# Second attention, wide heads: value matmuls of two successive key blocks issued in one run

## The chip, the cores and the metric

One Trainium2 chip, one core of it. The metric is the device time of one execution of the whole program in microseconds (us); lower is better. Three executions of the kernel before took 4496.97, 4497.19 and 4498.85 us, median 4497.19 us.

## The reference

Sixteen images of 128 channels by 32 by 32 pixels pass through four layers: (a) self-attention with 8 heads of 16 channels and a residual; (b) a whitening and coloring transform that needs the covariance of all images; (c) a group norm, a spatial gate and a second attention, followed by a feed-forward part and another norm; (d) a small attention with one head of 128 channels. The change lies in the second attention of layer (c). There every image has three groups of heads: two groups of four heads with 16 channels each ("standard", kind S), and one group of two heads with 64 channels each (kind D, the "wide" ones):

```
sc = einsum('bqd,bkd->bqk', qm, km) / sqrt(64)
parts.append(einsum('bqk,bkd->bqd', softmax(sc), vm))      # for two sets of weights
```

All 1024 pixels are both queries and keys, so that each head has a 1024 by 1024 matrix of scores per image.

## The kernel before

`program` runs the stages one after another; `attend` builds both large attentions (tag a and tag c). Its work is laid out by `timetable` (it ends at line 203): every step of the work gets a time in units of a slot, the steps are sorted by it, and each engine then issues its own part of the sorted list in that order. An engine never takes a later step before an earlier one. For tag c there are 48 slots per image, 16 for each of the three groups. One slot of the wide group is one key block of 128 keys (`kc`, 0 to 7) against one half of the queries (512 columns): two halves of eight key blocks.

What a wide slot holds:

- **score** (lines 578 and 582), at the slot's time + 0.01. TensorE makes the transposed scores of both heads: three products of f16 halves per head and one that takes the maximum away, so four matmuls of 512 columns per head. The two heads use rows 0 to 63 and 64 to 127 of the array and run beside each other. The result goes to two of three PSUM banks (`st`, line 251), used in turn.
- **exp** (line 699): ScalarE turns each of the two banks into `e`, one activation a head. There are four buffers `e` (line 261), so four slots' worth.
- **esum** (line 493, 490 for the first block): GpSimd adds the two heads' `e` into a running sum. In the last image VectorE does it for the second half (line 863).
- **pv** (line 597), two slots later + 0.12: TensorE multiplies `e` by the values, f32, accumulating over the eight key blocks in one PSUM bank (`po`, line 252). The two heads use columns 0 to 63 and 64 to 127 of the array; each shows as two records of 512 columns.
- **pair** (line 548 for S heads): the raw scores of a later group, 1024 keys a step, into one of two double banks (`mr`, line 250), from which VectorE takes the row maxima (line 833). In the wide slots these are the pairs of the next image's first and second group, 26 in slots 2 to 15, spread evenly in time. Once in the wide slots comes a **turn** (line 562): a transpose of maxima which VectorE cuts into two halves (lines 850 and 852).

Two waits of TensorE matter. Before a score step it waits until the third bank back is free again (line 520), which for a wide score is the bank that the first exp of the score step just before empties:

```python
                if step in mr_n:
                    n = mr_n[step]
                    slot = slot_of(n)
                    if n > 2:
                        pe.wait_ge(mr_free, n - 2)
                if step in st_n:
                    n = st_n[step]
                    if n > 3:
                        pe.wait_ge(st_free, n - 3)
```

and before a pair it waits until VectorE has read the pair two back (line 516). ScalarE waits before an exp for the value matmuls and the sum of four slots earlier, since they read the same buffer `e`.

The order on TensorE around slots 3 to 8 of a wide group is, before the change (P is a pair, s a score, v3 the value matmuls of key block 3):

```
s3 v1 P P | s4 v2 P | s5 P v3 P | s6 v4 P P | s7 v5 P P | s8 v6 P P
```

Of the kernel before, what the change touches and what calls it, by code (L numbers as in the profile page):

```python
# [82 lines left out]
def in_halves(mixed, b, g):  # L83
    return mixed and b == 0 and g < 2
# [20 lines left out]
def timetable(groups):  # L105
# [9 lines left out]
    add = lambda time, *step: at.append((time, len(at), step))  # L115
    place = PLACES[mixed]
    for b in range(NB):
        start = b * size
        ahead = start - size
        add(ahead + place["load"], "load", b)  # L120
        if b == 0 or not mixed:
            add(ahead + place["reach"], "reach", b)
            add(ahead + place["bound"], "bound", b)
            add(ahead + place["bound"] + 0.01, "ratio", b)
            add(ahead + place["bound"] + 0.80, "scales", b)
        for i in range(4):
            add(ahead + place["qk"][i], "qk", b, i // 2, i % 2)
        made = ahead + place["qk"][3]
        add(made + 0.25, "split", b)
        add(made + 2.80, "stackstore", b)  # L130
        for i in range(6):
            add(made + 4.80 + i, "stackload", b, i)
        for i in range(2):
            add(ahead + place["v"][i], "v", b, i)
        if mixed:
            for i in range(4):
                add(ahead + place["dqk"][i], "dqk", b, i // 2, i % 2)
            add(ahead + place["dqk"][3] + 0.30, "dsplit", b)
        for g, group in enumerate(groups):
            first = start + SLOTS * g  # L140
            until = first - place["lead"][g]
            if in_halves(mixed, b, g):
                for half in range(2):
                    chunks, (begin, end) = (KC // 2 * half, KC // 2 * half + KC // 2), place["first"][2 * g + half]
                    for i in range(16):
                        add(begin + (end - begin) * i / 16, "pair", b, g, i // 2 % 2, chunks[0] + i // 4, i % 2)
                    add(end + place["lowest"], "lowest", b, g, *chunks)
                    add(end + place["turn"], "turn", b, g, *chunks)
            else:
                for i in range(16 * group.twos):  # L150
                    if mixed and b == 0:
                        begin, end = place["first"][4]
                        when = begin + (end - begin) * i / 16
                    elif mixed:
                        when = until - (16 * group.twos - i) / place["rate"][g]
                    else:
                        when = until - SLOTS + i // 2 + place["maxima"][i % 2]
                    add(when, "pair", b, g, i // 16, i % 16 // 2, i % 2)
                if mixed and b == 0:
                    until = place["first"][4][1]  # L160
                add(until + place["lowest"], "lowest", b, g, 0, KC)
                add(until + place["turn"], "turn", b, g, 0, KC)
            for half in range(2):
                for kc in range(KC):
                    slot = first + KC * half + kc
                    add(slot + place["score"], "score", b, g, half, kc, 0)
                    if group.kind == "S":
                        add(slot + place["score2"], "score", b, g, half, kc, 1)
                    else:
                        add(slot + place["score"] + 0.01, "esum", b, g, half, kc)  # L170
                    add(slot + 2 + place["values"], "pv", b, g, half, kc)
                add(first + KC * (half + 1) + 1 + place["evac"], "evac", b, g, half)
            done = first + SLOTS + 2
            if group.kind == "D":
                add(first + SLOTS + place["dsum"], "dsum", b, g)
                done = first + SLOTS + place["dsum"] + 0.3
            add(done, "sums", b, g)
            add(done + 1.5, "recip", b, g)
            add(done + 1.9, "invstore", b, g)
            if g == 1:  # L180
                add(done + 0.05, "move", b)
            add(done + 3.2, "wide", b, g)
            if g:
                add(done + 4.7, "norm", b, g)
        for i in range(2):
            add(start + size + place["proj"][i], "proj", b, i)
        add(start + size + place["proj"][1] + 1.9, "store", b)
        add(start + size + place["proj"][1] + 1.9, "residual", b + 1)
# [27 lines left out]
def attend(nc, tag, groups, shared, W, x_in, xe_in, res_in, out, scratch, scale_s, scale_d, bias, most, final, early=None, nx=None, styles=None):  # L216
# [9 lines left out]
    d_g = next((g for g, x in enumerate(groups) if x.kind == "D"), None)  # L226
    s_heads = sum(g.n for g in groups if g.kind == "S")
    steps = timetable(groups)
    st_n = numbered(steps, qk=1, dqk=1, score=2)
    mr_n = numbered(steps, bound=1, v=1, pair=1, turn=1, dsum=1, proj=1)  # L230
# [1994 lines left out]
```

## Time and profile before

| | |
|---|---|
| median of three executions | 4497.19 us |
| lowest, highest | 4496.97, 4498.85 us |
| the profiled execution | 4496.6 us |
| its span, first to last instruction | 4494.8 us |
| TensorE busy | 4081.4 us (91%) |
| VectorE busy | 3559.5 us (79%) |
| ScalarE busy | 3117.1 us (69%) |
| GpSimd busy | 1544.6 us (34%) |
| mean granted TensorE clock | 0.966 |

The second attention runs from about 1970 to 3958 us. One image takes 130.7 us of it. Busy time is not work at full speed: matmul records overlap, since a matmul's record starts before the one ahead has ended, so the distance between two starts tells what one costs. Records of both heads start within 10 ns of each other and are counted together in the text.

### The profile page before, as it was taken

The page shows a single profiled execution, that of the slowest core. Times are in us where ns is not written, and L with a number is a line of the kernel's source. Part 1 is how long each engine was busy: PE and PEld are TensorE (multiplying, and loading weights), DVE is VectorE, ACT ScalarE, POOL GpSimd, SP SyncE. Part 2 cuts the span into 40 slices and gives each one's busy share as a digit, 9 for nine tenths or more (in the row PEclk, how much of TensorE's full clock was granted, in tenths as well). Part 3 has the DMA queues.
Part 4 walks back from the last instruction along what each step waited for, and adds up shares of the span by engine and source line. Part 5 has one row for each costly group of instructions (what it writes and reads, how often), then busy time and mean ns, then how long its engine had stood idle before and what let it go on. Part 6 is the DMA issues. An engine that isn't in the chain of part 4 may idle for free. (4 is left out here: it accounts for less than half of the span.)

```text
span 4494.8 us, 68664 instructions
## 1 busy us (share of the span) xinstructions
PE 4081.4 (91%) x25550; PEld 1197.0 (27%) x25550; DVE 3559.5 (79%) x4190; ACT 3117.1 (69%) x5561; POOL 1544.6 (34%) x850
## 2 busy tenths in 40 slices
PE   4999999999998776699999999999999999959998
PEld 1222222222221642122222222222222222213333
DVE  7999999999997356787777887777788777558884
ACT  1888888888888445367777777777777777725554
POOL 1111111111110023243345544333554433227997
PEclk6999999999999988799999999999999999979999
DMA  2322322332231234202212121121211111012221
GB/s 60 57 58 49 77 58 46 68 64 51 54 67 49 85 141 174 57 23 47 51 42 51 39 46 37 42 51 42 51 39 46 39 40 42 17 65 71 95 81 60
DMA packets 144281, 261.96 MB, mean 58 GB/s; under 512 B 58192, under 2 KB 58192, under 8 KB 143824
## 3 DMA queue, kind: packets, MB, share of 16 engines
q1 hardware_dynamic: 143952, 257.61, 22.3%
q8 instruction: 201, 3.29, 0.3%
q14 instruction: 128, 1.05, 0.1%
HBM read 155.13 MB, written 85.13 MB: 53 GB/s over the span
## 5 line engine op out<-in xcount | busy, mean ns | idle before, releaser
L699 ACT ACTIVATE c_e<-banks 128x512 f32<-128x512 f32 x2560 | 1388.1, 595 | 597.1 <-PE banks L582 328.0
L833 DVE TENSOR_REDUCE c_mx<-banks 128x2 f32<-128x1024 f32 x1280 | 1525.0, 1220 | 345.3 <-PE banks L548 190.8
L833 DVE TENSOR_REDUCE a_mx<-banks 128x2 f32<-128x1024 f32 x1024 | 1208.9, 1219 | 64.0 <-PE banks L548 54.2
L699 ACT ACTIVATE a_e<-banks 128x512 f32<-128x512 f32 x2048 | 1110.9, 595 | 178.8 <-PE banks L572 156.6
L597 PE MATMUL banks<-a_e,a_vs 128*32 128x512 f32 x4096 | 546.1, 605 | 0.2 <-ACT a_e L699 0.2
L597 PE MATMUL banks<-c_e,c_vs 128*32 128x512 f32 x4096 | 545.5, 605 | 0.0
L493 POOL TENSOR_TENSOR c_esum<-c_e,c_esum 128x1024 f32<-128x1024 f32 x217 | 511.5, 2357 | 35.0 <-ACT c_e L699 10.5
L548 PE MATMUL banks<-a_stack 48*128 48x512 f16 x2048 | 391.3, 391 | 78.7 <-DMA a_stack<-k_halves 26.1
L572 PE MATMUL banks<-a_stack 50*128 50x512 f16 x2048 | 399.5, 387 | 48.4 <-ACT a_e L699 35.0
L572 PE MATMUL banks<-c_stack 50*128 50x512 f16 x2048 | 398.2, 385 | 45.6 <-ACT c_e L699 36.2
L548 PE MATMUL banks<-c_stack 48*128 48x512 f16 x2048 | 377.0, 387 | 23.6 <-DVE c_mx L833 17.0
L490 POOL TENSOR_TENSOR c_esum<-c_e,made 128x1024 f32<-128x1024 f32 x31 | 58.7, 1893 | 689.7 <-ACT c_e L699 689.7
L454 POOL TENSOR_TENSOR a_parted<-a_reach,a_over 128x1 f32<-128x1 f32 x16 | 3.0, 190 | 823.7 <-DVE a_reach L815 823.7
L597 PE MATMUL banks<-c_e,c_vd 128*64 128x512 f32 x1024 | 276.6, 619 | 0.0
L572 PEld LDWEIGHTS banks<-c_stack 50*128 50x128 f16 x2048 | 98.7, 93 | 582.8 <-ACT c_e L699 550.1
L1843 PE MATMUL banks<-d_e,d_vd 128*128 128x512 f32 x512 | 250.0, 616 | 0.6 <-ACT d_osb L1897 0.6
L572 PEld LDWEIGHTS banks<-a_stack 50*128 50x128 f16 x2048 | 99.3, 93 | 567.7 <-ACT a_e L699 544.7
L578 PE MATMUL banks<-c_dparts 64*128 64x512 f16 x1536 | 208.8, 376 | 2.6 <-ACT c_e L699 2.6
L548 PEld LDWEIGHTS banks<-c_stack 48*128 48x128 f16 x2048 | 96.7, 94 | 408.3 <-DVE c_mx L833 258.2
L556 PE MATMUL banks<-c_dparts 64*128 64x512 f16 x1536 | 202.6, 376 | 1.9 <-DVE c_mx L833 1.8
L1892 ACT ACTIVATE d_e<-banks 128x512 f32<-128x512 f32 x256 | 138.0, 591 | 88.4 <-PE banks L1830 88.3
L548 PEld LDWEIGHTS banks<-a_stack 48*128 48x128 f16 x2048 | 100.2, 94 | 331.2 <-DVE a_mx L833 239.4
(356 smaller groups left out, 4439.5 us busy)
## 6 DMA issues: line engine op xcount, KB each, us to landing
a_stack<-q_halves SPq DMA_DIRECT2D x96, 128.0 KB, 4.3
a_stack<-k_halves SPq DMA_DIRECT2D x96, 128.0 KB, 7.3
c_stack<-q_halves SPq DMA_DIRECT2D x96, 128.0 KB, 4.1
c_stack<-k_halves SPq DMA_DIRECT2D x96, 128.0 KB, 7.0
early_x<-in_x SPq DMA_DIRECT2D x16, 512.0 KB, 9.1
a_res<-in_x SPq DMA_DIRECT2D x16, 512.0 KB, 4.1
q_halves<-a_parts SPq DMA_DIRECT2D x16, 512.0 KB, 2.9
k_halves<-a_parts SPq DMA_DIRECT2D x16, 512.0 KB, 3.8
```

The source lines that it names most:

```text
L454: nc.gpsimd.tensor_tensor(parted[:, 0:n_s], reach[:, 1:1 + n_s], over[:, 0:n_w:3], ALU.mult).then_inc(ratio_step, 1)
L490: nc.gpsimd.tensor_tensor(dst, src, nought, ALU.add).then_inc(esum_done, 1)
L493: nc.gpsimd.tensor_tensor(dst, src, dst, ALU.add).then_inc(esum_done, 1)
L548: mm = nc.tensor.matmul(slot[:, h, :], stack[0][p][rows, two, queries], stack[1][p][rows, two, keys], start=True, stop=True)
L556: mm = nc.tensor.matmul(slot[:, h, :], dparts[0][p][rows, a, queries], dparts[1][p][rows, c, keys], start=(t == 0), stop=(t == 2))
L572: nc.tensor.matmul(bank_of(n - 1 + h), stack[1][p][rows, two, keys], stack[0][p][rows, two, queries], start=True, stop=True).then_inc(st_f ...
L578: nc.tensor.matmul(bank_of(n - 1 + h), dparts[1][p][rows, c, keys], dparts[0][p][rows, a, queries], start=(t == 0), stop=False)
L597: mm = nc.tensor.matmul(po[width * h:width * h + width, :], v, src[:, h, :], start=(kc == 0), stop=(kc == KC - 1), skip_group_check=True, ...
L699: nc.scalar.activation(e[q % 4][:, 2 * i + h, :], bank_of(n - 1 + h), ACT.Exp).then_inc(st_free, 1)
L833: nc.vector.tensor_reduce(mx[j % 2][:, :, i, qc, half], slot[:, :, :], AX.X, ALU.max).then_inc(mr_free, 1)
L1843: mm = nc.tensor.matmul(po, vd[p][:, kc, :], e[block_of(b, half, kp) % 8][:, c, :], start=(kc == 0), stop=(kc == KC - 1), skip_group_check ...
L1892: nc.scalar.activation(e[q % 8][:, c, :], bank_of(n - 1 + c), ACT.Exp).then_inc(st_free, 1)
```

## The change

Value matmuls of even key blocks (0, 2, 4, 6) of the wide group are placed 0.99 slots later, just ahead of those of the odd block that follows. Everything else keeps its place.

```diff
@@ -168,7 +168,8 @@
                     else:
                         add(slot + place["score"] + 0.01, "esum", b, g, half, kc)
-                    add(slot + 2 + place["values"], "pv", b, g, half, kc)
+                    behind = 0.99 if group.kind == "D" and kc % 2 == 0 else 0.0
+                    add(slot + 2 + place["values"] + behind, "pv", b, g, half, kc)
                 add(first + KC * (half + 1) + 1 + place["evac"], "evac", b, g, half)
```

The order on TensorE around slots 3 to 8 becomes:

```
s3 v0 v1 P P | s4 P | s5 P v2 v3 P | s6 P P | s7 v4 v5 P P | s8 P P
```

No other step stands between the two value steps of a run, in any image. Value matmuls of block 6 of the second half move past one score step of the next image's first group.

## Rows read from the trace of the kernel before

**Rows 1.** The page's first line: span and count of instructions

```profile
span 4494.8 us, 68664 instructions
```

**Rows 2.** Busy time by stretch: us, then PE, PEld, DVE, ACT, POOL, clock, DMA

```profile
1000.00:1500.00 500.00, 446.55 (x3013) 112.34 (x3010) 414.48 (x449) 416.76 (x761) 51.76 (x44) 0.99 0.23 56
...
2755.10:2793.30 38.20, 38.11 (x259) 10.81 (x255) 33.97 (x33) 18.44 (x34) 34.27 (x16) 1.00 0.11 30
```

**Rows 3.** Waits within one wide group, 2624.59 to 2660.81: us, times, longest

```profile
ACT c_e L699 <- PE banks L582: 19.6, 15, 2.1
PEld banks L548 <- DVE c_mx L833: 9.6, 13, 0.8
```

**Rows 4.** Groups of instructions in the same stretch: count, busy us, mean ns, idle before

```profile
L833 DVE TENSOR_REDUCE c_mx<-banks 128x2 f32<-128x1024 f32 x27 | 31.8, 1217 | 3.3 <-PE banks L548 3.0
L493 POOL TENSOR_TENSOR c_esum<-c_e,c_esum 128x1024 f32<-128x1024 f32 x12 | 28.2, 2352 | 2.0 <-ACT c_e L699 0.7
```

**Rows 5.** Timeline of one wide slot with one pair: start, duration, engine, line

```profile
2768.85 0.39 PE L548 MATMUL banks<-c_stack 48*128 48x512 f16 x2
...
2769.08 0.81 PE L578 MATMUL banks<-c_dparts 64*128 64x512 f16 x6
...
2769.73 0.38 PE L582 MATMUL banks<-c_dmax,c_sel 64*128 64x512 f16 x2
...
2770.04 1.08 PE L597 MATMUL banks<-c_e,c_vd 128*64 128x512 f32 x4
2770.22 1.08 ACT L699 ACTIVATE c_e<-banks 128x512 f32<-128x512 f32 x2 [1.33 <-PE banks L582]
2771.04 0.11 PEld L548 LDWEIGHTS banks<-c_stack 48*128 48x128 f16 x3 [0.81 <-DVE c_mx L833]
```

**Rows 6.** Timeline of PE at the end of the stage: three value steps in one run

```profile
3953.95 0.82 PE L578 MATMUL banks<-c_dparts 64*128 64x512 f16 x6
3954.61 0.38 PE L582 MATMUL banks<-c_dmax,c_sel 64*128 64x512 f16 x2
3954.91 2.80 PE L597 MATMUL banks<-c_e,c_vd 128*64 128x512 f32 x12
```

**Rows 7.** Timeline in an S slot: a score step that waits for the exp before it

```profile
2804.53 1.08 ACT L699 ACTIVATE c_e<-banks 128x512 f32<-128x512 f32 x2 [0.15 <-PE banks L572]
...
2805.17 0.10 PEld L572 LDWEIGHTS banks<-c_stack 50*128 50x128 f16 x2 [0.31 <-ACT c_e L699]
```

**Rows 8.** Timeline in an S slot: pairs that wait for the maxima, and the reverse

```profile
2737.96 1.22 DVE L833 TENSOR_REDUCE c_mx<-banks 128x2 f32<-128x1024 f32 x1
...
2738.94 0.69 PE L548 MATMUL banks<-c_stack 48*128 48x512 f16 x4
...
2739.23 0.10 PEld L548 LDWEIGHTS banks<-c_stack 48*128 48x128 f16 x2 [0.41 <-DVE c_mx L833]
2739.37 2.36 DVE L833 TENSOR_REDUCE c_mx<-banks 128x2 f32<-128x1024 f32 x2 [0.19 <-PE banks L548]
```

**Rows 9.** Timeline of the turn in a wide group, and its second cut

```profile
2783.11 0.33 PE L562 MATMUL banks<-mats_sb,c_negm 128*128 128x128 f32 x1
2783.37 0.39 PE L548 MATMUL banks<-c_stack 48*128 48x512 f16 x2
...
2783.86 0.28 DVE L852 SCALAR_TENSOR_TENSOR c_low<-banks,c_top 32x128 f16<-32x128 f32 x1
```

**Rows 10.** Timeline from the last wide slot into the next image's first group

```profile
2793.03 0.39 PE L548 MATMUL banks<-c_stack 48*128 48x512 f16 x2
...
2793.75 1.08 ACT L699 ACTIVATE c_e<-banks 128x512 f32<-128x512 f32 x2 [0.68 <-PE banks L572]
...
2794.80 0.38 PE L572 MATMUL banks<-c_stack 50*128 50x512 f16 x2
...
2796.40 0.38 PE L572 MATMUL banks<-c_stack 50*128 50x512 f16 x2
...
2797.72 0.39 PE L572 MATMUL banks<-c_stack 50*128 50x512 f16 x2
```

**Rows 11.** The busy time by stretch again: the last image's wide group

```profile
3921.00:3957.80 36.80, 34.54 (x206) 8.51 (x202) 14.89 (x12) 18.44 (x34) 22.07 (x9) 0.95 0.26 88
```

## The prediction

> **What bounds the kernel now.** I began with the span [rows 1] and then asked for the busy time of one wide group alone, since the change touches nothing else. In that stretch of 38.20 us TensorE is busy 38.11 at the full granted clock (1.00, which is 2.4 GHz), VectorE 33.97, GpSimd 34.27, ScalarE 18.44 [rows 2]. TensorE bounds it, but VectorE and GpSimd stand close behind. The waits say the same: ScalarE waits 19.6 us for the scores, and TensorE's own matmuls hardly wait; the 9.6 us that weight loads of pairs are put down to VectorE are gaps between loads under running matmuls [rows 3]. VectorE has 27 maxima of 1.22 us there and is idle ahead of them for 3.3 us in all [rows 4].
>
> **What one slot costs.** I read the distances between starts [rows 5]. A pair takes 0.22 us. The three products of the score take 0.65 us, so one step of them 0.215, and the score step 0.86 in all. From the last step of the score (line 582) to the value matmuls are 0.31 us instead of 0.215, and from there to whatever follows 1.01. So a slot without pairs is 0.65+0.31+1.01 = 1.97 us, with two pairs 2.41. In the last image, which has no pairs, I take 1.98 for it.
>
> **What is saved.** At the very end of the stage three value steps stand in one run already [rows 6]: six passes in 2.80 us. The last pass lasts 0.60, and the first is followed by the second after 1.08-0.60 = 0.48 [rows 5]. The other four distances are then (2.80-0.60-0.48)/4 = 0.43. A value step that joins a run costs 0.86, where one by itself costs 0.31+1.01-0.22 = 1.10 beyond the plain step. Each joined pair saves 0.24 us. There are 8 of them in an image and 16 images, so 128 x 0.24 = 31 us, if nothing else moves. The slots with and without a change of layout show the cost that is saved, 0.09 us going in, 0.05 within and 0.10 coming out. The Trainium skill says that changing the tiling mode drains TensorE, changing only the tile does not (TensorEngine Tiling (Array Packing), Key Properties). By that rule alone the change would gain the 31 us, and the kernel would take 4466; the trace agrees that a switch costs something.
>
> **What is exposed.** The value matmuls do something besides their work: they stand between two score steps, and while they run ScalarE empties the banks and VectorE reads the pairs. After the change every even slot has no value matmuls at all. Two waits can then appear.
>
> Wait one, for ScalarE. A wide score step writes two of three banks, so it needs the first exp of the score step just before. From line 582 to the start of the exp are 0.49 us [rows 5], and from the start of an exp to a score step that was waiting for it 0.64 [rows 7]. So a score step starts no sooner than 0.65+0.49+0.64 = 1.78 us after the start of the one before. Until now it starts at least 1.97 later and never waits. In an even slot TensorE has only 0.86 and two pairs, 1.30, so it stands 0.48 us; with one pair 0.71.
>
> Wait two, for VectorE. There are two pair buffers. VectorE starts 0.43 us after a pair's matmul if it is free, the next one 2.36-1.22 = 1.14 after the last if it is not, and the pair two later can start 1.27 after VectorE's start [rows 8]. Now the pairs came evenly, two per 2.41 us, that is 1.20 each, just above 1.14. With the change four of them come between one run of value matmuls and the next, and none during the 2.8 us of score and run: VectorE runs dry in that time and holds TensorE up in the other.
>
> **The walk.** I go through the TensorE order of slots 2 to 15 with these numbers, in blocks from the first step after one value run to the first after the next. A joined run takes 0.31+0.48+0.86+0.53 = 2.18 us from the last score or pair step to the next step (0.53 is 1.01-0.48), so 2.82 from the start of a score step. The first block (P P, s2, P P, s3, run) in full: pairs at 0 and 0.22, VectorE on them from 0.43 and 1.57. Score s2 at 0.43. The third pair may start at 0.43+1.27 = 1.70, VectorE takes it at 2.71. The fourth at 1.57+1.27 = 2.84. Score s3 at 3.05 (wait one would have allowed 0.43+1.78 = 2.21). The run ends at 3.05+2.82 = 5.87. Before, the same work took 2 x 2.41 = 4.82, so +1.05. The others by the same rules:
> - slots 4 and 5 (P P s4 P s5 P run), second score held by ScalarE until 2.21 and the run behind a pair: 5.24 against 4.82, +0.42.
> - slots 6 and 7 (P s6 P P s7), held by ScalarE: 4.81 against 4.60, +0.21.
> - slots 8 and 9, like slots 2 and 3: +1.05.
> - slots 10 and 11, like 6 and 7: +0.21.
> - slots 12 and 13, which open with the turn: it adds 0.26 on TensorE in both kernels, and VectorE's second cut ends 1.03 after it, 2784.14 against 2783.11 [rows 9]. 5.63 against 5.08, +0.55.
> - slots 14 and 15 (P s P P s P run): 5.02 against 4.82, +0.21.
>
> Together +3.70 us an image. Then the joined run of blocks 6 and 7, which falls into the next group. Before: from the pair at 2793.03 to the score at 2797.72 are 4.69 us [rows 10]. After: the next score waits for the first exp (exp starts 0.72 after that pair, +0.64 = 1.36), the work to the score after it takes the 1.60 that it took (2794.80 to 2796.40), and the joined run takes 2.18 from that score: 1.36+1.60+2.18 = 5.14. So +0.45, of which nothing is won back, as the S slots behind it are bound by ScalarE's four exps.
>
> The last image has no pairs, VectorE is busy 14.89 of 36.80 us [rows 11]: a block is 1.78+2.82 = 4.60 against 2 x 1.98, +0.64, seven times, +4.5.
>
> Sum: 15 x (3.70+0.45) + 4.5 = **+66.7 us**. The profiled execution took 4496.6 us, 1.8 over its span and 0.6 under the median of 4497.19. On the median the sum gives 4563.9, on the profiled one 4563.3. I say 4563.5.
>
> Costed at nothing: GpSimd's sums, 2.35 us each in slots that were 2.41 and become 2.67 on average, so that they fall less behind than now [rows 4]. The buffers `e`: an exp needs the value matmuls of four slots before, and even those held back stand ahead of its own score on TensorE. The evacuation of the first half in slot 9, which has more room than before, since the next value run is a slot later. The DMAs and the sync queue: no step of theirs moves in the order, all of them stretch with the slots. One reciprocal (0.34 us) on VectorE may fall among crowded pairs; it adds up to 0.3 us an image, 5 us, kept for the range.
>
> **The rivals.**
> - *Only ScalarE's wait counts* (the maxima keep up, say because the pairs drain faster than I read). Then four-pair blocks cost 0.25, the others as above; an image costs 1.80+0.45, and the sum is 15 x 2.25 + 4.5 = 38: 4535. Against it: 27 maxima by 1.22 us fill 31.8 of 36.2 us already [rows 4], and an idle VectorE can't make it up. The Trainium skill warns that tiling speeds up TensorE but not what reads PSUM, which may become the bottleneck (TensorEngine Tiling (Array Packing), PSUM Bottleneck). That rule is this case's wait two against wait one. Chance 0.18.
> - *The saving without the waits* (the other side): faster. If score steps can start before the first exp of the last is done, only the joined runs are left, 4497-31 = 4466. It decides at 0.24 us of stall per block: below that the kernel gains. Rows 7 speak against it, where exactly this wait holds a score up. Chance 0.07.
> - *A lower clock or a longer queue.* TensorE will stand for about 14% of a wide group. If that lowers the granted clock to the half level (1.2 GHz) for a tenth of 16 groups of 43 us, it adds 0.1 x 690 = 69 us at worst, half of it likelier: 4600. Against it: in a stretch where TensorE was busy 446.55 of 500 us the clock stayed at 0.99 [rows 2]. In the last image's wide group it fell to 0.95 with TensorE busy 34.54 of 36.80 [rows 11], so it isn't excluded. Chance 0.08.
> - *No change* (order on TensorE in effect the same, or stalls that just eat the 31 us): 4497, chance 0.02.
> - My forecast: 0.65.
>
> **How the numbers follow.** The likeliest case is 4563.5. For it alone I'd give 4552 to 4578 (0.1 us either way per block of VectorE's pace is 11 us, the reciprocal 5). The range takes in the case of ScalarE's wait alone below and a small part of the clock case above: 4532 to 4588. A difference of 0.2%, 9 us, is about what a measurement tells from none here. Faster by more than that 0.07, within it 0.02, slower 0.91.
>
> **What would show it.** Wide groups from first to last score step 36.2 us now, about 39.9 after; TensorE idle ahead of line 578 for ScalarE and ahead of line 548 for VectorE, where there is next to none now; about 1 us of idle VectorE in every four-pair block; value runs of 1.94 us for two steps (0.48+2x0.43+0.60). It is wrong if the wide groups are shorter than 36.2 us, if every score step starts within 1.5 us of the last without waiting, or if the time grows in the S slots.

## The result, and the profile after

The changed kernel takes 4560.99 us (median of 4 runs, 4559.11 to 4568.53), the kernel before 4498.02 (4496.97 to 4507.9, 4 runs). The ratio is 1.0136, with a 95% interval of 1.0119 to 1.0153: 63 us slower. The profiled execution took 4560.18 us.

First the page's first line, then the busy time by stretch for the wide group of one image (the columns as in [rows 2]), both of the changed kernel. All line numbers from 171 on are one higher than before.

```profile
span 4558.4 us, 68664 instructions
```

```profile
2782.90:2821.70 38.80, 35.23 (x243) 10.63 (x239) 31.23 (x32) 17.44 (x32) 34.22 (x15) 1.00 0.11 29
```

TensorE is busy 35.23 of 38.80 us, where it was busy 38.11 of 38.20 [rows 2]. So it stands still for 3.6 us, at an unchanged clock of 1.00. No engine has taken over as the busiest one; what has grown is waiting. The groups of instructions of that stretch show for whom:

```profile
L834 DVE TENSOR_REDUCE c_mx<-banks 128x2 f32<-128x1024 f32 x27 | 31.5, 1215 | 6.4 <-PE banks L549 6.3
...
L549 PE MATMUL banks<-c_stack 48*128 48x512 f16 x54 | 10.0, 384 | 3.4 <-DVE c_mx L834 3.4
```

VectorE is idle for 6.4 us ahead of its 27 maxima (3.3 before, [rows 4]), and TensorE stands 3.4 us ahead of pairs for VectorE, where that was 0.1. Each engine waits for the other, in turns. TensorE's waits for ScalarE hardly show in such a list, since matmul records overlap; they are read from the distances between score steps, further down. The timeline of one block, slots 2 and 3, shows the turns:

```profile
2786.59 0.61 PE L549 MATMUL banks<-c_stack 48*128 48x512 f16 x4
...
2787.02 4.62 DVE L834 TENSOR_REDUCE c_mx<-banks 128x2 f32<-128x1024 f32 x4 [0.96 <-PE banks L549]
2787.03 0.81 PE L579 MATMUL banks<-c_dparts 64*128 64x512 f16 x6
...
2788.31 0.39 PE L549 MATMUL banks<-c_stack 48*128 48x512 f16 x2 [0.24 <-DVE c_mx L834]
...
2789.44 0.39 PE L549 MATMUL banks<-c_stack 48*128 48x512 f16 x2 [0.74 <-DVE c_mx L834]
...
2789.66 0.81 PE L579 MATMUL banks<-c_dparts 64*128 64x512 f16 x6
...
2790.32 0.38 PE L583 MATMUL banks<-c_dmax,c_sel 64*128 64x512 f16 x2
...
2790.62 1.94 PE L598 MATMUL banks<-c_e,c_vd 128*64 128x512 f32 x8
...
2792.49 0.61 PE L549 MATMUL banks<-c_stack 48*128 48x512 f16 x4
```

The reader is to see: VectorE comes to the block after 0.96 us of nothing, then has four maxima without a break in 4.62 us. The third and the fourth pair wait for it (starts 1.72 and 2.85 us into the block; the walk had 1.70 and 2.84). Both value steps stand in one run of 1.94 us, with 1.87 from its start to the next pair (0.48+0.86+0.53). The block takes 2792.49-2786.59 = 5.90 us; the walk had 5.87.

And the timeline behind the last wide slot, which answers to [rows 10]:

```profile
2824.03 0.39 PE L549 MATMUL banks<-c_stack 48*128 48x512 f16 x2
2824.26 0.38 PE L573 MATMUL banks<-c_stack 50*128 50x512 f16 x2
...
2825.41 0.39 PE L573 MATMUL banks<-c_stack 50*128 50x512 f16 x2 [0.55 <-ACT c_e L700]
...
2827.18 0.38 PE L573 MATMUL banks<-c_stack 50*128 50x512 f16 x2
2827.49 1.94 PE L598 MATMUL banks<-c_e,c_vd 128*64 128x512 f32 x8
2829.36 0.39 PE L573 MATMUL banks<-c_stack 50*128 50x512 f16 x2
```

Here the wait for ScalarE's exp stands openly, 0.55 us. From the pair at 2824.03 to the score at 2829.36 are 5.33 us, 4.69 before.

Taken from the starts of the score's last step (line 582, now 583), the distances between wide slots of one image are, in us:

| slots | 1-2 | 2-3 | 3-4 | 4-5 | 5-6 | 6-7 | 7-8 | 8-9 | 9-10 | 10-11 | 11-12 | 12-13 | 13-14 | 14-15 |
|---|---|---|---|---|---|---|---|---|---|---|---|---|---|---|
| before | 2.40 | 2.63 | 2.41 | 2.20 | 2.41 | 2.41 | 2.63 | 2.41 | 2.20 | 2.41 | 2.45 | 2.41 | 2.41 | 2.41 |
| after | 2.40 | 2.63 | 3.27 | 1.80 | 3.27 | 1.80 | 3.27 | 2.63 | 3.05 | 1.80 | 3.32 | 1.96 | 3.32 | 1.80 |

They are the same to 0.01 us in the first 15 images. In the same terms, from a wide group to the next, one image takes 134.70 us and took 130.68: +4.02. All 16 wide groups, from the first to the last start of that step, show in one row of each kernel (shortest, middle and longest duration in ns, then the first and the last start):

```profile
L582 PE MATMUL banks<-c_dmax,c_sel x512: 375/375/631, 1971.2 to 3954.6; 64*128 64x512 f16 x171
```

```profile
L583 PE MATMUL banks<-c_dmax,c_sel x512: 375/376/376, 1974.7 to 4018.6; 64*128 64x512 f16 x171
```

The first row is of the kernel before, the second of the changed one: 1983.4 us and 2043.9, so +60.5 (fourteen times 4.02, 3.85 into the last image, and 0.36 within it). The remaining 3 us or so of the spans' difference of 63.6 lie ahead of the first wide slot (1974.7 against 1971.2 us), in work that the change does not touch. They are scatter: over all ten kernels of this document the first pair of the second attention starts at 1832.2 to 1842.9 us, in either order. (The second attention begins there, with its first image's maxima and standard groups; 1970 us, where the text further up has it begin, is its first wide slot.)

### The profile page after: what moved, and what is told of

Read it like the earlier page. It is cut to its first block and busy times, and to the rows that moved or that the text cites. A ratio compares the mean times of both kernels' runs of the same rounds, so it can differ in the third digit from the quotient of the medians.

```text
span 4558.4 us, 68664 instructions
## 1 busy us (share of the span) xinstructions
PE 4079.2 (89%) x25550; PEld 1207.0 (26%) x25550; DVE 3549.3 (78%) x4190; ACT 3119.8 (68%) x5561; POOL 1543.9 (34%) x850
## 5 line engine op out<-in xcount | busy, mean ns | idle before, releaser
L598 PE MATMUL banks<-c_e,c_vd 128*64 128x512 f32 x1024 | 247.7, 605 | 0.0
```

Of the source, the lines that this page charges most:

```text
L598: mm = nc.tensor.matmul(po[width * h:width * h + width, :], v, src[:, h, :], start=(kc == 0), stop=(kc == KC - 1), skip_group_check=True, ...
```

## The experiments

The theory was that a joined run saves 0.24 us, and that the value matmuls which it takes away had covered two waits: of the next score for ScalarE's exp, and of the pairs for VectorE's maxima. The rivals: only the first wait, only the second, or a cost of the joined run itself. So each wait was shortened in both orders by leaving out a part of the work, and the changed order is always compared with its own partner in the old one.

**Shorter maxima.** Only 256 of each 512 keys are read for the maxima of the second attention, in the order of before and in the changed order.

```diff
-                    nc.vector.tensor_reduce(mx[j % 2][:, :, i, qc, half], slot[:, :, :], AX.X, ALU.max).then_inc(mr_free, 1)
+                    nc.vector.tensor_reduce(mx[j % 2][:, :, i, qc, half], slot[:, :, 0:256 if mixed else 512], AX.X, ALU.max).then_inc(mr_free, 1)
```

> Order of before; VectorE's maxima of the second attention read only 256 of each 512 keys (half the work of that line left out). Partner of max_short_held. Theory (TensorE bounds the wide slots, apart from two small waits of 0.2 us for VectorE): wide slots of 2.41 us stay, an image's wide group shrinks by 0.4 us at most; the S slots are bound by ScalarE and win a little. Total 4480 to 4497. Rival (VectorE bounds the wide slots already): wide slots fall well below 2.3 us and the total by 50 us or more.

> The change, with the same shortened maxima. Theory of both waits: wait two is gone, so the four-pair blocks shrink from 5.90 to about 5.07 us (1.78 from score to score, then 2.82 plus pairs), only ScalarE's wait is left, and the difference to max_short_alone is about +35 to +45 us. Rival 'ScalarE's wait alone explains the 63 us': the difference to the partner stays about +63. Rival 'VectorE alone': the difference falls to zero or below.

Measured: 4475.58 us (4473.45 to 4478.06) and 4518.42 (4515.66 to 4528.83), a difference of +42.8; the profiled wide groups differ by 40.6 from first to last. The difference lies in the expected range of 35 to 45. The old order gains 23 us from shorter maxima, more than expected (4480 to 4497 us). Some 16 of it lie ahead of the first wide slot, in the second attention's first image (the last step of the first wide score starts at 1954.9 us, not 1971.2); in the wide slots it is 0.44 an image, where the two distances of 2.63 us become 2.41. In the held order the stalls of 0.24 and 0.74 us for VectorE in slots 2 and 3 are gone, and what sets the pace is the score's wait (timeline of TensorE alone, held order):

```profile
2758.11 0.81 PE L579 MATMUL banks<-c_dparts 64*128 64x512 f16 x6
2758.76 0.38 PE L583 MATMUL banks<-c_dmax,c_sel 64*128 64x512 f16 x2
2758.97 0.86 PE L549 MATMUL banks<-c_stack 48*128 48x512 f16 x4
2759.88 0.82 PE L579 MATMUL banks<-c_dparts 64*128 64x512 f16 x6
```

From score to score are 1.77 us; 1.78 had been worked out. All seven distances from an even to an odd slot are now 1.78 to 1.80. The two pairs last 0.86 us together and not 0.61, so the fourth still waits 0.25 us for VectorE, but the score's wait covers that. With ScalarE's wait alone the change thus costs 2.58 us an image (132.82 against 130.24), its saving and its tail included. It isn't all: 20 us of the 63 need full maxima.

**Shorter first exp.** The first of the two exps of a wide slot takes 64 of 512 columns.

```diff
-                        nc.scalar.activation(e[q % 4][:, 2 * i + h, :], bank_of(n - 1 + h), ACT.Exp).then_inc(st_free, 1)
+                        cols = 64 if groups[g].kind == "D" and h == 0 else 512
+                        nc.scalar.activation(e[q % 4][:, 2 * i + h, 0:cols], bank_of(n - 1 + h)[:, 0:cols], ACT.Exp).then_inc(st_free, 1)
```

> Order of before; the first of the two exps of a wide slot takes 64 of 512 columns (the rest of that activation left out). Partner of exp_short_held. Nothing waits for that exp before the change, so 4490 to 4500 us, within noise of before.

> The change, with the same shortened first exp, which frees the bank about 0.45 us sooner (score to score 1.33 instead of 1.78). Theory of both waits: the two big blocks stay at 5.90 us since VectorE holds them, the blocks of slots 4-5 and the three-pair blocks shrink by 0.1 to 0.2 us, the wide group of an image by about 0.5 us, the last image by 3; the difference to its partner is about +50 to +57 us. Rival 'ScalarE's wait alone': nearly all stalls go and the difference falls to about -10 us.

Measured: 4495.78 us (4491.21 to 4503.93, 10 runs) and 4552.97 (4550.3 to 4554.91), a difference of +57.2, just above the expected 50 to 57. The wide group became 0.31 us shorter, not 0.5. In the old order one thing did wait for that exp, against what was expected: the last image's wide group is 31.14 us there and not 33.48. With a shorter exp the two big blocks stay where they were (timeline of TensorE alone, held order; the maxima are line 835 here):

```profile
2781.71 0.61 PE L549 MATMUL banks<-c_stack 48*128 48x512 f16 x4
...
2783.43 0.39 PE L549 MATMUL banks<-c_stack 48*128 48x512 f16 x2 [0.25 <-DVE c_mx L835]
2784.56 0.39 PE L549 MATMUL banks<-c_stack 48*128 48x512 f16 x2 [0.74 <-DVE c_mx L835]
...
2787.61 0.61 PE L549 MATMUL banks<-c_stack 48*128 48x512 f16 x4
```

5.90 us from the first pair to the first pair of the next block, as with full exps, and the same two waits for VectorE. The waits overlap. In the two big blocks VectorE's is the longer one (2.63 us from score to score), so a shorter exp gives nothing there. In the smaller ones ScalarE's holds at 1.80, but VectorE's stands close behind: a shorter exp makes 1.50 or 1.72 of it, where 1.43 is left with shorter maxima as well. Of the 4.02 us that an image loses, shorter maxima take away 1.44 and the shorter exp 0.27, both together 3.77. So neither rival with a single wait stands.

**Both shortened.** The two edits together.

> Order of before with both shortenings (maxima over half the keys in the second attention, first exp of a wide slot over 64 of 512 columns; the rest of both left out). Partner of both_short_held. Both theories: like max_short_alone, 4472 to 4478 us, wide slots of 1.98 us plus 0.215 a pair.

> The change with both shortenings. Theory (a joined run saves 0.24 us, and all of the loss is the two waits): score to score 1.33 us where two pairs and a score take 1.30, so nearly every stall is gone and the saving shows: five or six blocks of an image 0.2 us shorter than in the partner, the wide group about 1.2 us shorter, the tail into the next group still 0.6 longer for ScalarE's full exps there; the difference to the partner is -5 to -15 us. Rival (a joined run costs something of its own, or ScalarE and VectorE lose by the bunching in another way): the difference stays above +10 us.

Measured: 4477.34 us (4475.92 to 4484.49) and 4481.06 (4479.12 to 4485.29): +3.7, against an expected -5 to -15. One image takes 130.49 us in the held order and 130.24 in the other. Nearly all of the loss went with the two waits (59 of the 63 us), and the rival's +10 did not come either, but the gain that was to show did not: the sign is the other one. Two reasons are in the profile: stalls that stayed, and a saving that only moved. The distances from even to odd slots are 1.43 us in five blocks and 1.57 in two, 10.3 together; a score and two pairs need 1.30 and a score and one pair 1.07, 8.9 together, so that 1.4 us of stall an image is left of 5.6 (14.4 less 8.9 in the changed kernel). The pace that ScalarE allows became only 0.37 us shorter (1.43 against 1.80), not 0.45, and in the two blocks of 1.57 the fourth pair still waits for VectorE, which the record of two pairs shows by its 0.86 us (timeline of TensorE alone, held order):

```profile
2753.44 0.86 PE L549 MATMUL banks<-c_stack 48*128 48x512 f16 x4
2754.14 0.81 PE L579 MATMUL banks<-c_dparts 64*128 64x512 f16 x6
```

And the 1.2 us by which the wide group was to become shorter, which it did (34.55 against 35.78 from first to last score step), is no gain to that extent: 0.86 of it is the value step of block 4 of the second half, which stood ahead of the last score step and now stands behind it. With the tail of 0.6 us, which had been expected, an image then comes out 0.25 us longer and not shorter. The joined run itself costs what it should: an odd slot with two pairs takes 3.27 us from score step to score step, which is 0.31+0.48+0.86+0.53 for the run, 0.65 for the products and 0.44 for the pairs. No cost of its own is seen.

**Half of the runs.** Only blocks 0 and 4 of each half are held back.

```diff
-                    behind = 0.99 if group.kind == "D" and kc % 2 == 0 else 0.0
+                    behind = 0.99 if group.kind == "D" and kc % 4 == 0 else 0.0
```

> Only blocks 0 and 4 of each half are held back, so half of the joined runs, the blocks of slots 2-3, 6-7, 10-11 and 14-15 of the walk, and no run that moves into the next group. Theory: slots 2-3 lose 0.85 us, the three-pair ones 0.25, 14-15 about 0.25, where they stand between ordinary slots: an image gains 1.5 to 1.9 us, the whole kernel 20 to 29 us, so 4518 to 4527, less than half of the 63 since the second four-pair block, the turn and the tail are spared. Rival (a loss per held step, whatever stands around it): half of 63, so 4530.

Measured: 4525.9 us (4521.98 to 4529.78), beside 4497.47 for the kernel before on the same chip: ratio 1.0061, interval 1.0043 to 1.0079, +28.4. The profiled wide groups give +22.2. The total lies inside what theory said (4518 to 4527), but between it and the rival's 4530 the total can't choose; the blocks can. An image takes 132.28 us, +1.60, within the 1.5 to 1.9 of the theory and below half of 4.02. The blocks at slots 2-3 and 6-7 have the distances of the full change (2.63 and 3.27 us, 1.80 and 3.27), and the slots between them those of before. It also prices the tail: without a joined run that falls into the next group, the last wide score is 95.32 us ahead of the next image's first one in most images, where it is 95.95 with it. So the tail costs 0.63 us.

**Value matmuls between pairs.** No step is joined. In slots 6 and 7 they stand between the two pairs instead of ahead of both.

```diff
-                    add(slot + 2 + place["values"], "pv", b, g, half, kc)
+                    later = 0.28 if group.kind == "D" and (half, kc) in ((0, 4), (0, 5)) else 0.0
+                    add(slot + 2 + place["values"] + later, "pv", b, g, half, kc)
```

> No value step is joined; the order of before, but in slots 6 and 7 of a wide group the value matmuls stand between the two pairs and not ahead of both. Theory: there the fourth of four crowded pairs waited 0.22 us for VectorE (the slot of 2.63 us), and now it doesn't: slot 7 to 8 takes 2.41, an image 0.22 us less, the kernel 3 us less, which only the profile can tell: 4493 to 4497. Rival (that slot is long for another reason): 2.63 stays.

Measured: 4495.42 us (4493.1 to 4505.87, 10 runs) beside 4497.47, ratio 0.9996, interval 0.9986 to 1.0006, which can't be told from none. In the profile the distance of 2.63 us between slots 7 and 8 is 2.41 in every image, and the wide groups are 3.2 us shorter from first to last. So that slot was long because of crowded pairs, as theory said. It is the fastest version seen with all of the work in it, by an amount that only the profile can tell.

## Why the prediction was right, and where it was not

Forecast +66.7 us on the median, 4563.5; measured +63.0, 4560.99. By its steps:

- **What is saved.** 0.24 us a joined pair: right. The run costs 1.87 us from its start to the next step, as worked out (0.48+0.86+0.53). By the Trainium skill's rule that a change of tiling mode drains TensorE (TensorEngine Tiling (Array Packing), Key Properties) the kernel would have gained. The trace agrees that a switch costs something, and the time went the other way, since the switch hid nothing and the matmuls did. The value steps also change from f16 to f32, at the same places; that the layout costs and not the type is seen where both steps are f32 (kernel before, another stage):

```profile
4234.57 1.98 PE L1843 MATMUL banks<-d_e,d_vd 128*128 128x512 f32 x4
4236.48 1.07 PE L1804 MATMUL banks<-d_z,mats_sb 128*64 128x512 f32 x2
```

From the first record's last pass (0.59 long, so it starts 1.39 into the 1.98) to the first pass of the second record (1.91) are 0.52 us, where its last three passes stand 0.43 apart: 0.09 for the change of layout alone.

- **Wait one, ScalarE.** Right, and shown by both edits: 1.78 us from score to score with shorter maxima, 1.43 when the exp is shorter too.
- **Wait two, VectorE.** Right, and shown by both edits: the two big blocks stay at 5.90 us with the shorter exp and fall to 5.05 with shorter maxima (2757.67 to 2762.72). The Trainium skill's warning is that tiling speeds up TensorE and not what empties PSUM (TensorEngine Tiling (Array Packing), PSUM Bottleneck). The trace agrees in part: VectorE, which empties the pairs, holds TensorE for 3.4 us of a wide group, though it is busy for only 31.23 of 38.80 us, as its work comes in bunches.
- **The walk.** From the pair after slot 1's value matmuls to the one after slot 15's, 37.44 us were measured and 37.25 worked out. The side of before was off, however. The prediction says that TensorE's matmuls hardly wait and puts the old side at 33.56 us; it was 34.05 (2758.98 to 2793.03), mostly because two distances of 2.63 us held a wait of 0.22 each for VectorE; both become 2.41 with shorter maxima. The walk's own rule for pairs gives that wait, and it was applied to the new order only. So the wide group lost 3.39 us an image, not 3.70. One of the signs was misplaced as well: from first to last score step the group was to take 39.9 us and takes 38.74 (36.22 before). The whole loss was added there, but the value step of block 4 of the second half, 0.86 us, now stands behind the last score step (36.22+3.39-0.86 = 38.75).
- **The tail.** +0.64 us measured (5.33 against 4.69), +0.45 worked out. From the held score to the one after it are 1.77 us and not 1.60: the matmul between them (line 532, 531 before) starts 0.48 us after the score instead of 0.31, and this was taken as unchanged. What held it up is not shown. The sum of both steps, 4.03, is within 0.12 of the 4.15 forecast because the two errors have opposite signs; that is luck.
- **The last image.** This term was wrong: +4.5 forecast, next to none measured (the wide group from first to last score step is 33.84 us, against 33.48). The changed side came out as worked out: the blocks take 0.66 to 0.68 us more than 2 x 1.98 (1.78 or 1.80 and 2.84). The side of before was mis-sized, at 15 x 1.98 = 29.7 us: the same group held a stop that I had not read, in the timeline of the kernel before:

```profile
3945.77 1.08 ACT L699 ACTIVATE c_e<-banks 128x512 f32<-128x512 f32 x2 [3.30 <-POOL c_esum L493]
3946.41 0.38 PEld L578 LDWEIGHTS banks<-c_dparts 64*128 64x128 f16 x6 [3.04 <-ACT c_e L699]
3946.42 1.28 PE L578 MATMUL banks<-c_dparts 64*128 64x512 f16 x6 [2.17 <-ACT c_e L699]
```

GpSimd's sums were behind, ScalarE waited 3.3 us for one of them and TensorE 2.2 us for ScalarE, after which its products took 1.28 us instead of 0.81. The two distances around the stop are 4.62 and 3.16 us in place of 1.98. In the changed kernel the waits of ScalarE in that group name only TensorE:

```profile
ACT c_e L700 <- PE banks L583: 17.5, 16, 2.0
```

There the sum that was late ends over a microsecond ahead of the exp that needs it:

```profile
4005.48 2.80 POOL L494 TENSOR_TENSOR c_esum<-c_e,c_esum 128x1024 f32<-128x1024 f32 x1
4009.50 1.09 ACT L700 ACTIVATE c_e<-banks 128x512 f32<-128x512 f32 x2 [0.72 <-PE banks L583]
```

The timelines tell why. GpSimd's first seven sums follow each other at one pace in both kernels (16.87 us before, 16.84 after), and the eighth, with a multiplication ahead of it, ends 22.93 and 21.92 us after the start of the first. Without the stop the exp in slot 11, which needs it, would have begun 20.6 us after that start; in the changed kernel it begins after 23.1, since TensorE is slower. So most of the change is TensorE's slower pace. All five kernels with the old order have a stop of TensorE at this slot, of 1.4 to 2.2 us, and none of the five with held steps has one there. I had costed GpSimd at nothing, which is true of 15 images.

- **The clock rival.** It didn't come: TensorE stood for 9% of the wide group, not 14%, and the granted clock is 1.00 there, 0.966 over the span as before.

Most of the measured 63 us is thus mechanism, 60.5 between the first and the last wide slot. By its own terms the forecast was 66.7 against these 60.5; scatter outside of what was changed brought the total nearer to it, which is luck too.

## What to carry to other kernels

A matmul that is moved takes its cover with it: before joining two steps, ask what other engines do while each of them runs, and write down the shortest distance that buffers and latencies allow between what is left. Here the switch of layout cost 0.24 us, and the value matmuls between two score steps had hidden 0.5 to 1.3 us of waiting. With few buffers, work that comes evenly is worth more than work that comes in runs: four maxima of 1.2 us with two buffers hold TensorE up even though VectorE has time to spare over the block. Apply such a walk to the old order as well, and look at the one image that differs from the others by itself.

## What was not expected of the hardware

In the last image of the kernel before, VectorE's sum (line 863) and GpSimd's (line 493) ran beside each other on the same kind of operand, and both took longer than alone. In the timeline:

```profile
3940.52 7.59 DVE L863 TENSOR_TENSOR c_esum<-c_e,c_esum 128x1024 f32<-128x1024 f32 x3 [0.34 <-ACT c_e L699]
...
3942.35 3.34 POOL L493 TENSOR_TENSOR c_esum<-c_e,c_esum 128x1024 f32<-128x1024 f32 x1
```

GpSimd's took 3.34 us where the mean is 2.35 in a group that VectorE sums nothing in [rows 4]. Of VectorE's three, the first took 2.96 us and the second 3.18; the third, with GpSimd done, took 1.23, as all later ones do. The first ends 1.08 us after the GpSimd instruction that ran beside it (a multiplication until 3942.40), the second 1.08 us after GpSimd's sum (3945.69), and the one of this kind in the changed kernel 1.09 (4009.37 after 4008.28). It looks as though VectorE's did most of its work only once GpSimd's was done. That is read from the timelines, and no run took them apart.

After TensorE's stop of 2.17 us there its products ran at half pace for a while, and the granted clock says why (busy time by stretch, the columns as in [rows 2]):

```profile
3948.00:3950.00 2.00, 2.00 (x8) 0.33 (x8) 0.48 (x2) 1.08 (x2) 0.00 (x0) 0.50 0.01 4
```

It is at the lower level, 0.50, which is 1.2 GHz, and back at 0.98 in the two microseconds after. The kernel of before with shorter maxima has the same stop at the same place, and its clock stays at 1.00 behind it:

```profile
3923.42 0.82 PE L578 MATMUL banks<-c_dparts 64*128 64x512 f16 x6 [2.18 <-ACT c_e L699]
```

So a stop of this length alone doesn't decide it.
